# DLRM tower on one core: dense part of layer 1 and layer 3 of the tiles made in front of the next pair products

**Profiler page.** How to read it: one execution, slowest core, us unless ns; L and a number is a source line. 1 busy time by engine, 2 the same in 40 slices (tenths; PEclk the granted TensorE clock), 3 DMA queues, 4 the chain that set the end, 5 groups by cost and what they waited for, 6 DMA issues and landing times. The chain is left out here.

```text
span 120.4 us, 2635 instructions
## 1 busy us (share of the span) xinstructions
PE 105.6 (88%) x1036; PEld 91.8 (76%) x1036; DVE 85.6 (71%) x170; ACT 78.1 (65%) x146; POOL 56.6 (47%) x64
## 2 busy tenths in 40 slices
PE   0058999899999999999999996699599979999991
PEld 0045787788888888888888986698589968999990
DVE  5599979999999998989552799697136680476002
ACT  4087738999999898893943699579335480447020
POOL 3377777787877777787771000078003800000000
DMA  3899999995578978852120000001100100000000
GB/s 92 244 410 404 379 389 389 347 304 192 193 299 240 340 226 252 352 203 60 45 65 22 0 5 0 5 22 46 27 0 5 44 22 5 0 0 8 0 0 1
DMA packets 5582, 16.97 MB, mean 141 GB/s; under 512 B 1473, under 2 KB 1729, under 8 KB 5442
## 3 DMA queue, kind: packets, MB, share of 16 engines
q1 hardware_dynamic: 3890, 13.64, 31.5%
q0 software_dynamic: 1536, 3.15, 9.1%
q10 hardware_dynamic: 144, 0.02, 0.1%
HBM read 16.80 MB, written 0.00 MB: 140 GB/s over the span
## 5 line engine op out<-in xcount | busy, mean ns | idle before, releaser
L337 POOL DMA_INDIRECT rows<-tbl,ids_sb x48 | 53.5, 1114 | 16.8 <-issue 12.0
L509 DVE TENSOR_SCALAR onehot<-ids_row,row_number 128x1024 fp32r<-128x1024 int32 x49 | 33.6, 754 | 1.9 <-PE acc_ps L620 1.4
L355 DVE COPY z<-dots_ps 30x128 f32<-30x128 f32 (+5 forms) x80 | 21.0, 263 | 5.9 <-PE dots_ps L682 3.8
L378 ACT ACTIVATE z<-dots_ps 30x128 f32<-30x128 f32 (+5 forms) x80 | 19.7, 246 | 8.3 <-PE dots_ps L682 7.1
L610 PE MATMUL acc_ps<-onehot,table_hi 128*128 128x512 f32 x68 | 17.3, 407 | 7.7 <-ACT table_hi L378 7.7
L610 PEld LDWEIGHTS acc_ps<-onehot,table_hi 128*128 128x128 f32 x68 | 13.1, 196 | 10.8 <-issue 7.2
L378 ACT ACTIVATE table_hi<-table_raw 128x1024 fp32r<-128x1024 f32 (+1 forms) x16 | 15.1, 979 | 7.9 <-DMA table_raw<-picked_tables 7.9
L682 PE MATMUL dots_ps<-cols 128*64 128x52 f32 x512 | 16.4, 222 | 4.1 <-DVE z L355 2.0
L682 PEld LDWEIGHTS dots_ps<-cols 128*64 128x64 f32 x512 | 15.6, 138 | 5.3 <-issue 2.4
L522 DVE TENSOR_TENSOR table_lo<-table_raw,table_hi 128x1024 fp32r<-128x1024 f32 (+1 forms) x16 | 17.1, 1113 | 0.1
L620 PE MATMUL acc_ps<-onehot,table_lo 128*128 128x512 f32 x68 | 17.1, 404 | 0.0
(11 more groups left out here) (43 smaller groups left out, 76.3 us busy)
## 6 DMA issues: line engine op xcount, KB each, us to landing
table_raw<-picked_tables SPq DMA_DIRECT2D x14, 512.0 KB, 7.2
ids_row<-ids_picked SPq DMA_DIRECT2D x7, 512.0 KB, 4.6
table_raw<-w SPq DMA_DIRECT2D x1, 1536.0 KB, 9.7
rows<-tbl,ids_sb POOLq DMA_INDIRECT x48, 4.4
w_sb<-w SPq DMA_DIRECT2D x1, 512.0 KB, 10.6
table_raw<-picked_tables SPq DMA_DIRECT2D x2, 128.0 KB, 4.8
dense_sb<-dense SPq DMA_DIRECT2D x1, 256.0 KB, 9.7
ids_sb<-ids ACTq DMA_DIRECT2D x1, 24.0 KB, 3.7
```

What stands on the lines that cost most here:

```text
L337: nc.gpsimd.indirect_dma_start(rows[:, t % GATHER_RING, n, :], None, tables[GATHERED[n]][:, :], index).then_inc(rows_in[t][g], 16)
L355: last = copy(z[QUAD * q:QUAD * q + rows_of, t % 2, :, QUAD * s + b0:QUAD * s + b1], src.rearrange("i b c -> i c b"))
L378: return nc.scalar.activation(dst, src, ACT.Copy)
L509: nc.vector.tensor_scalar(onehot[:, c], ids_row[:, pair % IDS_RING], row_number[first_row][:, c:c + 1], None, ALU.is_equal).then_inc(oneho ...
```

**Starting point.**

| | us |
|---|---|
| median of three runs | 122.82 |
| lowest and highest run | 122.56, 123.43 |
| the profiled execution: device time | 122.21 |
| the profiled execution: span from first to last instruction | 120.4 |
| TensorE busy | 105.6 (88% of the span) |
| VectorE busy | 85.6 (71%) |
| ScalarE busy | 78.1 (65%) |
| GpSimd busy | 56.6 (47%) |

**Reference program.**

```python
e = jnp.stack([tbl_0[ids[:, 0]], ..., tbl_25[ids[:, 25]]], axis=1)     # 512 x 26 x 128
combined = jnp.concatenate([dense_features[:, None, :], e], axis=1)    # 512 x 27 x 128
interactions = jnp.einsum('bnd,bmd->bnm', combined, combined)
z = jnp.concatenate([dense_features, interactions[:, TRIU_I, TRIU_J]], axis=1)
h = jnp.concatenate([z, r_dense_features], axis=1)                     # 512 x 607
h = jnp.maximum(h @ W_top1 + b_top1, 0.0)                              # 512 x 512
h = jnp.maximum(h @ W_top2 + b_top2, 0.0)                              # 512 x 256
y = h @ W_top3                                                         # 512 x 1
```

**Change tried.** Five things are different.

1. The dense part of layer 1 of tile 1 and layer 3 of tile 0 stand in front of dots of tile 2. Before, the dense part stood behind these dots, and layer 3 of tile 0 between their halves.
2. Layer 3 of tile 1 stands in front of dots of tile 3, no longer between their halves; the dense part of tile 2 has its place between the halves, and before stood behind them.
3. `h2_ps` of tile 0 lies in `turn_ps`, no longer in `acc_ps`; `y_ps` of tiles 0, 2 and 3 lies in `turn_ps[0]`.
4. The waits follow: layer 2 of tile 0 waits until all groups of tile 2 have been copied out of `turn_ps`; transposes of tile 3 wait until `y` of tile 0 has been copied; the dense part of tile 1 waits neither for `h2` nor for `y` of tile 0; layer 2 of tile 1 no longer waits for `y` of tile 0.
5. Layer 3 waits for ScalarE's half of `h2` ahead of its first matmul and for VectorE's half ahead of its second; tile 1 waits for both at the start.

```diff
--- before.py
+++ after.py
@@ -217,12 +217,12 @@
             return acc_ps[0][:, o * P:(o + 1) * P] if o < H1_ACT else acc_ps[1][:, 0:P]
 
         def h2_ps(t, o):
-            if t >= TILES - 2:
+            if t != 1:
                 return turn_ps[o][:, 0, :]
             return acc_ps[0][:, 3 * P:4 * P] if o == 0 else acc_ps[1][:, P:2 * P]
 
         def y_ps(t):
-            return turn_ps[1][0:1, 1, :] if t >= TILES - 2 else acc_ps[1][0:1, 2 * P:3 * P]
+            return turn_ps[0][0:1, 1, :] if t != 1 else acc_ps[1][0:1, 2 * P:3 * P]
 
         ids_in = sem("ids_in")
         breathed = sem("breathed")
@@ -641,6 +641,8 @@
                 pe.wait_ge(rows_in[t][g], 16 * len(GROUPS[t][g]))
                 if m == 1:
                     pe.wait_ge(dense_moved, 3)
+                if t == TILES - 1:
+                    pe.wait_ge(y_moved, 1)
                 if m >= 2:
                     engine = mover(*GROUP_AT[m - 2])
                     pe.wait_ge(turned_moved[engine], moved_count(engine, *GROUP_AT[m - 2]))
@@ -693,10 +695,12 @@
                 for o in range(K1):
                     if t >= 1 and o == 0:
                         pe.wait_ge(h1_ready["scalar"], t)
-                        pe.wait_ge(h2_ready["scalar"], min(t, TILES - 2))
+                    if t >= 2 and o == 0:
+                        pe.wait_ge(h2_ready["scalar"], 2)
                     if t >= 1 and o == H1_ACT:
                         pe.wait_ge(h1_ready["vector"], t)
-                        pe.wait_ge(y_moved, min(t, TILES - 2))
+                    if t >= 2 and o == H1_ACT:
+                        pe.wait_ge(y_moved, 2)
                     nc.tensor.matmul(h1_ps(o), w1_sb[:, CHUNKS, o * P:(o + 1) * P],
                                      dense_t[:, t * P:(t + 1) * P], start=o in (0, H1_ACT), stop=False,
                                      skip_group_check=True)
@@ -713,7 +717,9 @@
             def layer2(t):
                 if t == 0:
                     pe.wait_ge(w2_in, 16)
-                if t >= 1:
+                    for engine in ("scalar", "vector"):
+                        pe.wait_ge(turned_moved[engine], moved_count(engine, 2, len(GROUPS[2]) - 1))
+                if t >= 2:
                     pe.wait_ge(y_moved, t)
                 pe.wait_ge(h1_ready["scalar"], t + 1)
                 for o in range(K2):
@@ -727,9 +733,10 @@
             def layer3(t):
                 if t == 0:
                     pe.wait_ge(small_in, 16)
-                pe.wait_ge(h2_ready["scalar"], t + 1)
-                pe.wait_ge(h2_ready["vector"], t + 1)
-                for k in range(K2):
+                if t == 1:
+                    pe.wait_ge(h2_ready["vector"], t + 1)
+                for k, engine in enumerate(("scalar", "vector")):
+                    pe.wait_ge(h2_ready[engine], t + 1)
                     last = nc.tensor.matmul(y_ps(t), w3_sb[:, k:k + 1], h2[:, t % 2, k, :],
                                             start=(k == 0), stop=(k == K2 - 1))
                 last.then_inc(layer3_done, 1)
@@ -746,25 +753,33 @@
             turn(2, 1)
             dots(1)
             turn(2, 2)
-            for t in range(TILES):
-                if t >= 1:
-                    layer1_dense(t)
-                if t + 1 == TILES:
-                    layer3(t - 1)
-                layer1(t, range(H1_ACT))
-                layer1(t, (H1_ACT,))
-                layer2(t)
-                if t == 0:
-                    def between():
-                        layer3(0)
-                        turn(3, 0)
-                        turn(3, 1)
-                    dots(2, between)
-                if t == 1:
-                    turn(3, 2)
-                    turn(3, 3)
-                    dots(3, lambda: layer3(1))
-            layer3(TILES - 1)
+            layer1(0, range(H1_ACT))
+            layer1(0, (H1_ACT,))
+            layer2(0)
+            layer1_dense(1)
+            layer3(0)
+
+            def between():
+                turn(3, 0)
+                turn(3, 1)
+
+            dots(2, between)
+            layer1(1, range(H1_ACT))
+            layer1(1, (H1_ACT,))
+            layer2(1)
+            turn(3, 2)
+            turn(3, 3)
+            layer3(1)
+            dots(3, lambda: layer1_dense(2))
+            layer1(2, range(H1_ACT))
+            layer1(2, (H1_ACT,))
+            layer2(2)
+            layer1_dense(3)
+            layer3(2)
+            layer1(3, range(H1_ACT))
+            layer1(3, (H1_ACT,))
+            layer2(3)
+            layer3(3)
 
 
 def kernel(**inputs):
```

**Effect.** Run time went down by 1.3%.

The changed kernel takes 121.20 us (median of six runs, 120.87 to 122.07); six runs of the kernel before, beside it, have a median of 122.78. The ratio is 0.987, with a 95% interval of 0.983 to 0.992. The profiled execution took 120.96 us with a span of 119.1, against 122.21 and 120.4.

The account below looks back on a forecast made before the run. TensorE, busy 88% of the span, was taken as the bound, losing time in dry spells. Gains of 1.22 and 0.27 sum to 1.49 us; 122.82 - 1.49 = 121.3 us, range 120.5 to 122.3.

Parts of the forecast that it names:

- split wait: Last layer 3, tile 3: its first matmul runs in the 0.54 us dry spell, saving 0.27 us (bounds 0 to 0.27).
- Hidden work in front of tile 2's dots: Ahead of tile 2's dots, 1.53 us of moved work is hidden in TensorE's dry spell but for 0.06.
- The last gather is late next: Ahead of the last group's transposes, TensorE waits about 0.7 us for gather 47; tile 3's dots start 0.69 earlier.
- Layer 3 of tile 1 in the spell ahead of tile 3's dots: Ahead of tile 3's dots, its 0.53 us is hidden inside VectorE's copy of the last group.
- The dense part between the halves costs what it did behind them: Tile 2's dense part costs 1.00 us between the halves of tile 3's dots; layer 1 of tile 2 gains 1.22.
- Banks and new waits cost nothing: Moved h2 and y banks and their waits cost nothing; ScalarE reads h2 in the same 0.37 us.
- Rival 1: Gather 47 lands late, or dry restart and last layer 3 give less: gain 0.9 to 1.2; with rival 4, 0.24.
- Rival 2: VectorE's copies delay gather 47's descriptors, landing goes towards 4.4 us: 0.45 slower, 123.3 us; chance 0.05.
- Rival 3: Gather 47 is not waited for, TensorE keeps the whole 1.47: gain 2.27, 120.5 us; chance 0.03.
- Rival 4: Ahead of tile 2's dots, layer 3 waits longer for h2; 0.3 us makes the gain 1.2, 121.6; with rival 1, 0.24.
- the 81 ns: Per matmul with 128 columns: dense part 0.65 us, layer 3 0.32, gain about 1.3; the sum went by the trace instead.

Follow-up runs that it names:

- the dose experiments: The changed kernel without the memsets ahead of gathers 46 and 47 (ratio 0.987, tail 34.37 us), or with two more memsets ahead of gather 46 (tail 35.37 us).
- the pause removed: The changed kernel with gathers 45 to 47 following gather 44 at once and tile 2's dots waiting for gather 43: ratio 0.985, tail 34.10 us.

**Why the prediction was right, point by point.**

The forecast was 121.3 us and a gain of 1.49; measured are 121.20 and, by the tail, 1.33. That the time came within 0.1 us is in part luck: the profiled executions lie 1.25 apart and the medians 1.58, and 1.33 off the median of before would have been 121.49. All starts below are counted from the start of layer 2 of tile 0.

| step | forecast | measured |
|---|---|---|
| tile 2's dots start | 3.33 | 3.38 |
| they end | 8.36 | 8.41 |
| last gather issued | 12.12 | 12.17 |
| last group's transposes | 14.67 to 14.77 | 14.72 |
| tile 3's dots start | 15.88 | 15.88 |
| layer 1 of tile 2 | 20.88 | 20.98 |
| layer 2 of tile 2 | 24.45 | 24.66 |
| split wait | 0.27 | 0.31 |

- *Hidden work in front of tile 2's dots.* Right: 1.53 us of work for 0.11 of delay (3.38 against 3.27 before), where 0.06 was forecast. Layer 2 of tile 0, which starts behind a wait, took 1.86 (82.81 to 84.67) and not 1.80; its row is longer than that of tile 1 by the same 0.06 (2.02 for 1.96). Alone the part is worth 0.75, not 1.53.
- *The last gather is late next.* Right. It was the step on which the sum rested, and the dose experiments show it from both sides: 0.38 earlier gives 0.38, 0.73 later costs 0.62. The new idle time was to be 0.6 to 0.8 and the row shows 0.46; by starts the wait is 0.59 (0.85 less 0.26), where 97.41 - 96.73 = 0.68 was worked out, and the rest is the longer layer 1 in front (below). That tile 3's dots start at 15.88 to the hundredth is luck: the gather was 0.05 later than forecast, and the restart behind the wait cost 0.05 (1.16 for 1.11) and not the 0.10 that was added.
- *Layer 3 of tile 1 in the spell ahead of tile 3's dots.* Right; alone it kept the dots where they were.
- *The dense part between the halves costs what it did behind them.* **Wrong**, the one step that failed. I forecast 1.00 for it and 3.57 for the layer 1 behind. They took 1.09 and 3.68, and that is 0.2 of gain: 1.02 is left at layer 2 of tile 2 where 1.22 was forecast. The rows of before could have told: layer 1 of tile 3, which has a layer 3 ahead of it instead of a dense part, took 3.68 there as well (it started at 111.73 in that trace, and layer 2 at 115.41). Of the 0.2 the split wait gave 0.04 back, which leaves the 0.16 between 1.49 and 1.33. Layer 1 of tile 1 also takes 3.68 now (91.22 to 94.90), but that 0.1 disappears in the gather's wait.
- *The split wait.* Right, a little better than forecast.
- *Banks and new waits cost nothing.* Right: no row shows a wait on them, and h2 of tile 0 took ScalarE 0.37 us from its new bank as from the old.
- *Rival 1*, the gather eating more, did not happen: it landed after 2.50 us.
- *Rival 2*, VectorE in the way of the last gather: the cover was in fact gone, and it did no harm. VectorE's timeline after, at the time of the gather (94.98 to 95.93):

```profile
91.34 3.64 DVE L355 COPY z<-dots_ps 30x128 f32<-30x128 f32 x12 [0.91 <-PE dots_ps L684]
95.10 0.29 DVE L558 TENSOR_SCALAR h<-acc_ps 128x128 f32<-128x128 f32 x1
95.42 1.22 DVE L355 COPY z<-dots_ps 8x128 f32<-8x128 f32 x4
```

The 1.01 us of idle time is down to about 0.1, and the gather landed in 2.50 us. The rule of the Trainium skill that was cited for it, from "SBUF — State Buffer", section "SBUF: two separate sides", names copies from SBUF to SBUF; these read PSUM, and the trace goes along with it. What a copy from SBUF to SBUF would do here, these rows don't show.
- *Rival 3* needed a landing in 1.8 us and was out by that. With the pause removed its situation was made: the gain in the tail is then 1.98 (36.08 - 34.10), against the 2.27 worked out. The missing 0.29 can be read from the starts of that run. Tile 3's dots come 0.14 later than rival 3 has them (15.24 after the start of layer 2 of tile 0 for 15.10): 0.04 of that is in the start of tile 2's dots and 0.1 in layer 1 of tile 1, 3.68 for 3.57, which no wait hides there. The dense part's place costs another 0.20, and the split wait gives back 0.04. The 0.22 us wait for ScalarE's h2 takes no part in it.
- *Rival 4*, layer 3 of tile 0 waiting for h2, did not happen: it follows the dense part 0.99 us after its start with no idle time.
- By the 81 ns that the Trainium skill gives for a matmul in "TensorE: Matmul & The Clock Gate", section "Back-to-back issue gap", the dense part would be 0.65 us, an estimate. It took 0.99 ahead of tile 2's dots and 1.09 between the halves, and the measurement decides.

What stays open: why a group of matmuls takes 0.1 us more behind some neighbours than behind others. The rows have one pattern. The dense part is busy 1.06 behind layer 2 and 1.16 behind dots, layer 1 is busy 3.74 behind the dense part and 3.84 behind dots or layer 3: each time 0.10 more where the group in front has fewer than 128 columns of weights. The place between the halves adds one such place, layer 1 behind dots. The other 0.1 is in how soon the next group starts: dots 0.07 before the busy time of the dense part ends (100.70 + 1.16 - 101.79), layer 1 0.17 before it (102.18 + 1.16 - 103.17). No run varied the width of the weights alone, so this is a pattern and not a shown cause, and it doesn't explain the 0.14 of dividing the dots with layer 3 between, where both groups are narrow.

**What to carry to other kernels.**

Work that is moved into a dry spell gains what the next wait lets through, so follow the moved time to its next meeting with another engine: here 1.53 us of hidden work met a gather that moved by only 0.42. When you move a group on TensorE, price it by a row with the same neighbours, and count a division of a long uniform run as a cost of its own. A row of several instructions can hold a wait that has no entry of its own, so compare its length with that of the same work without one: 0.89 us for four transposes without memsets, 0.60 where nothing is waited for. When a delay is used to test a theory, read from the trace how large the dose was before judging the answer.

**What the runs showed of the hardware that I had not expected.**

- 64 float32 matmuls of the dots take 3.87 us in one run and 4.01 in two halves; a layer 1 group takes 3.57 behind a dense part and 3.68 behind dots or layer 3.
- These indirect gathers busy GpSimd for 0.95 us each, but back to back they started every 1.25 us; with a memset of 0.33 us between them it was every 1.44, so the memset cost 0.19 and not its length. One memset more where 0.37 us were idle already cost 0.15.
- Gathers issued beside the dots did not slow them (2.01 and 2.00 us a half).
